# A three-stage pipelined layer (state-space scan, then experts): new orders on all engines, other PSUM banks, a second product buffer, and a down router over four column groups

**Profiler page.** The page is one execution under the profiler, slowest core; times in us unless marked ns, Lnnn a source line. Parts: engine busy times, 40 slices in busy tenths (PEclk is TensorE's granted clock), DMA queues, the critical chain, the costliest instruction groups (busy, mean ns, idle before and its releaser), DMA issues.

```text
span 864.5 us, 40979 instructions
## 1 busy us (share of the span) xinstructions
PE 639.8 (74%) x19040; PEld 551.5 (64%) x19040; DVE 496.2 (57%) x1259; ACT 346.1 (40%) x551; POOL 29.7 (3%) x48
## 2 busy tenths in 40 slices
PE   4247567886789768886788868797789867786676
PEld 1135465776668765686767865677657866685675
DVE  4876877574756648474757567574756656431010
ACT  2502343545345343453445253443444352422322
POOL 2000000000000000000000000000000000000000
PEclk9567678797888988698889878998886988999668
DMA  8300220022100410012100410012101100011000
GB/s 234 72 1 3 57 56 3 4 67 42 22 3 3 99 28 3 4 48 55 28 3 3 99 19 13 4 48 57 28 13 42 38 16 17 4 39 29 3 2 16
DMA packets 70575, 28.69 MB, mean 33 GB/s; under 512 B 53328, under 2 KB 65792, under 8 KB 70144
## 3 DMA queue, kind: packets, MB, share of 16 engines
q1 hardware_dynamic: 70400, 26.02, 13.3%
HBM read 11.33 MB, written 6.29 MB: 20 GB/s over the span
## 4 chain that ended last, share of the span: by engine, by line
PE 66%; DVE 16%; issue 11%; ACT 5%; POOL 1%; ACTq 0%; DVEq 0%; POOLq 0%
PE bank L1091 64%; PE bank L1099 2%; ACT t L546 1%; DVE arena L827 1%; DVE cv L742 1%; ACT wx L529 1%; DVE xn L695 1%; ACT t L538 1%; DVE stats L664 1%; DVE tmp L895 1%; DVE arena L893 1%; DVE arena L894 1%; DVE tmp L892 1%; DVE arena L896 1%; DVE arena L891 1%
## 5 line engine op out<-in xcount | busy, mean ns | idle before, releaser
L529 ACT ACTIVATE wx<-bank 128x512 f32<-128x512 f32 x128 | 76.2, 597 | 127.0 <-PE bank L1091 127.0
L1091 PE MATMUL bank<-hot_u,tab 128*32 128x64 f32 x4096 | 78.6, 245 | 37.6 <-issue 31.9
L1091 PEld LDWEIGHTS bank<-hot_u,tab 128*32 128x32 f32 x4096 | 73.5, 127 | 42.6 <-issue 42.4
L1091 PE MATMUL bank<-wx,t 128*32 128x32 f32 (+1 forms) x2048 | 66.8, 240 | 35.2 <-ACT t L546 17.3
L1091 PEld LDWEIGHTS bank<-wx,t 128*32 128x32 f32 (+1 forms) x2048 | 59.2, 150 | 40.5 <-issue 38.3
L538 ACT ACTIVATE t<-bank,im_row 128x512 f32<-128x512 f32 x64 | 40.5, 683 | 98.3 <-PE bank L1091 98.3
L1091 PE MATMUL bank<-hot_d,tab 128*64 128x64 f32 x2048 | 74.0, 239 | 3.8 <-DVE hot_d L641 3.8
L1091 PEld LDWEIGHTS bank<-hot_d,tab 128*64 128x64 f32 x2048 | 71.0, 154 | 5.3 <-issue 4.7
L1000 DVE TENSOR_TENSOR bank<-bank,bias_u 128x512 f32<-128x512 f32 x32 | 22.3, 698 | 86.4 <-PE bank L1091 86.2
L1091 PE MATMUL bank<-wdn,hs 64*32 64x64 f32 x2048 | 66.3, 225 | 2.1 <-ACT hs L551 1.5
L1091 PEld LDWEIGHTS bank<-wdn,hs 64*32 64x32 f32 x2048 | 64.1, 137 | 4.5 <-issue 3.6
(11 more groups left out here) (181 smaller groups left out, 975.9 us busy)
## 6 DMA issues: line engine op xcount, KB each, us to landing
arena<-cv SPq DMA_DIRECT2D x128, 64.0 KB, 2.0
xin<-in_L_attn_x SPq DMA_DIRECT2D x8, 256.0 KB, 3.1
tab<-in_expert_tables SPq DMA_DIRECT2D x1, 2048.0 KB, 9.7
wdn<-in_w_down SPq DMA_DIRECT2D x2, 1024.0 KB, 16.7
x_scratch<-x SPq DMA_DIRECT2D x8, 256.0 KB, 2.6
x_scratch<-xn SPq DMA_DIRECT2D x8, 256.0 KB, 3.0
xh<-x_scratch SPq DMA_DIRECT2D x16, 128.0 KB, 2.9
res<-x_scratch SPq DMA_DIRECT2D x32, 64.0 KB, 2.5
```

What stands on the lines that cost most here:

```text
L529: A.activation(wx[:, :, g * SLOTS:(g + 1) * SLOTS], bank[SEL_BANKS[layer][n % 4]][:].rearrange("p (o n) -> p n o", n=TOK), ACT.Copy).then_ ...
L1091: return T.matmul(o, l, r, start=start, stop=stop)
```

**Timings so far.**

- time, median of 3 runs: 866.96 us (865.04 to 871.4)
- profiled execution: its own time: 866.17 us
- profiled execution: span in the trace: 864.5 us
- TensorE matmul, busy: 639.8 us (74%), 19,040 instructions
- TensorE weight load, busy: 551.5 us (64%)
- VectorE, busy: 496.2 us (57%)
- ScalarE, busy: 346.1 us (40%)
- mean granted TensorE clock: 0.83
- chain that ended last: PE 66%, DVE 16%, issue 11%, ACT 5%
- down router: matmuls of `wdn` and `hs`: 66.3 us busy, 2,048 instructions

**Task.**

```python
x = x + attn(layernorm(x))     # projections, conv of 4 taps, silu, gated complex scan in chunks of 64, RMS norm, out projection
x = x + ffn(layernorm(x))

# ffn: two layers of this, with an exact gelu between them; tokens of 32x32 values (1,024 of them)
def kmoe(x_flat, W_router, A, B, scale, bias, ...):
    logits = x_flat @ W_router.T            # 64 experts; W_down has 64 x 4096 values
    vals, idx = top_k(logits, 2)
    probs = softmax(vals)
    xs = x_flat.reshape(-1, d_in1, d_in2)   # up: 32x32 -> 64x64, down: 64x64 -> 32x32
    Y = einsum('nkoi,nij,nkpj->nkop', A[idx], xs, B[idx])
    return einsum('nkop,nk->nop', Y, probs).reshape(...) * scale + bias
```

**Change tried.** TensorE: the eight groups of up selection run in one piece; the transposes of the first norm go to bank 7 and stand ahead of those of x; the pieces of the up products stand elsewhere between the scan's; both parts of the down router stand together, followed by the sums of squares, a folding matmul, the output projection and the gates; both halves of the first down products run ahead of the second ones. The down router writes four groups of 32 partitions: each sums half of the 64 products for one half of the tokens; ScalarE copies the result out (`down_logits`) and a matmul with `fold` adds the halves. The second half of the down products has banks (7, 2) and a half of `t12` of its own. The wait for the stored result (`out_sb`) stands ahead of group 3 of up selection alone. ScalarE's and VectorE's orders follow; `exponents` stand ahead of `phases`, and `exponentials` ahead of `second_products`.

```diff
+        fold = sb("fold", [P, TOK])
+        lgd = sb("lgd", [P, E])
-        t12 = sb("t12", [P, 2, 512])
+        t12 = sb("t12", [P, 2, 2, 512])
-        lo, sn, cs, dd, ep, dm, em = th, om, kk, ang, ang, rr, rr
+        lo, sn, cs, dd, ep, dm, em = th, om, kk, th, th, rr, rr
-        SEL_BANKS = ((4, 5, 6, 7), (6, 7, 4, 5))
+        SEL_BANKS = ((4, 5, 7, 6), (6, 7, 4, 5))
+        T2_BANKS = ((4, 5), (7, 2))
...
@@ ScalarE
-                A.activation(xnT[:], bank[0][:], ACT.Copy).then_inc(s["xnT"], 1)
+                A.activation(xnT[:], bank[7][:], ACT.Copy).then_inc(s["xnT"], 1)
...
-                    if g == 1:
-                        act.wait_ge(s["t2_used"], j + 1)
-                    A.activation(t12[:, t], bank[4 + t][:], ACT.Copy).then_inc(s["t2_in"], 1)
+                    A.activation(t12[:, g, t], bank[T2_BANKS[g][t]][:], ACT.Copy).then_inc(s["t2_in"], 1)
+            def down_logits(j):
+                act.wait_ge(s["lgd_ps"], j + 1)
+                A.activation(lgd[:], bank[4][:, 0:E], ACT.Copy).then_inc(s["lgd_in"], 1)
...
+                if f is not None:
+                    down_logits(f)
+                if a is not None:
+                    damping(a)
+                    conv_silu(a, 1)
                     gate(a, 0)
                     gate(a, 1)
-                    damping(a)
-                    conv_silu(a, 1)
                     conv_silu(a, 2)
...
@@ VectorE
+                V.tensor_tensor(fold[:], ident[:, 0:TOK], ident[:, TOK:2 * TOK], ALU.add).then_inc(s["zeros"], 1)
...
             def one_pass(a, b, f):
                 if b is not None:
                     turned(step, b)
+                if a is not None:
+                    first_norm(step, a)
+                    first_rows(a)
+                if b is not None:
                     scaled_x(b, 0)
                     scaled_x(b, 1)
-                if a is not None:
-                    first_norm(step, a)
-                if b is not None:
                     state_queries(step, b)
-                if a is not None:
-                    first_rows(a)
...
+                if b is not None:
+                    mean_square(b)
+                if a is not None:
                     conv(step, a, 2)
+                if f is not None:
+                    down_router(step, f)
                 if b is not None:
                     residual(b)
+                if f is not None:
+                    turned_hots(f, 1, 0)
+                    weighted(step, f, 1)
+                if b is not None:
                     second_norm(step, b)
                 if f is not None:
-                    down_router(step, f)
+                    turned_hots(f, 1, 1)
...
@@ TensorE
+                if layer == 0 and g == 3:
+                    pe.wait_ge(s["out_sb"], j)
+                    apart(pe)
...
-                    pe.wait_ge(s["out_sb"], j)
...
-                for f in range(part * F2 // 2, (part + 1) * F2 // 2):
-                    for t in range(2):
-                        rows_ = slice(t * F1, (t + 1) * F1)
-                        ins = mm(bank[4][t * HALF:(t + 1) * HALF, 0:E], hs[rows_, :, f], wdn[rows_, f],
-                                 f == 0, f == F2 - 1)
+                for f in range(part * F2 // 4, (part + 1) * F2 // 4):
+                    for q in range(2):
+                        for t in range(2):
+                            rows_ = slice(t * F1, (t + 1) * F1)
+                            out_ = slice((2 * q + t) * HALF, (2 * q + t + 1) * HALF)
+                            ins = mm(bank[4][out_, 0:E], hs[rows_, :, q * F2 // 2 + f], wdn[rows_, q * F2 // 2 + f],
+                                     f == 0, f == F2 // 2 - 1)
+            def down_folded(j):
+                pe.wait_ge(s["zeros"], 10)
+                pe.wait_ge(s["lgd_in"], j + 1)
+                mm(bank[4][0:TOK, E:2 * E], fold[:], lgd[:]).then_inc(s["lgf_ps"], 1)
...
             def one_pass(a, b, f):
                 if f is not None:
-                    up_choose(f, (0, 1, 2, 3))
+                    up_choose(f, (0, 1, 2, 3, 4, 5, 6, 7))
                 if b is not None:
                     end_keys(b, 0)
                     end_keys(b, 1)
+                if a is not None:
+                    first_norm(a)
+                if b is not None:
                     x_turned(b, 0)
                     x_turned(b, 1)
-                if f is not None:
-                    up_choose(f, (4, 5, 6, 7))
-                if b is not None:
                     general_path(b)
-                if a is not None:
-                    first_norm(a)
                 if f is not None:
                     up(f, 0)
                 if a is not None:
                     projections(a)
+                if f is not None:
+                    up(f, 1)
                 if b is not None:
                     scores(b)
                 if f is not None:
-                    up(f, 1)
+                    up(f, 2)
                 if b is not None:
                     updates(b)
-                if f is not None:
-                    up(f, 2)
-                if b is not None:
                     outputs_within(b, a)
                 if f is not None:
                     up(f, 3)
...
                 if f is not None:
                     down_router(f, 0)
+                    down_router(f, 1)
+                if b is not None:
+                    squares_summed(b)
+                if f is not None:
+                    down_folded(f)
+                if b is not None:
+                    projected(b)
                 if a is not None:
                     gates(a)
-                if b is not None:
-                    projected(b)
-                if f is not None:
-                    down_router(f, 1)
-                    down_choose(f, (0, 1, 2, 3))
+                if f is not None:
+                    down_choose(f, (0, 1, 2, 3, 4))
...
                 if f is not None:
                     down_first(f, 0)
+                    down_first(f, 1)
+                if b is not None:
+                    turned_hot(b + 1, "probs", "up_hot_ps", bank[1][0:E, 256:256 + 2 * TOK])
+                if f is not None:
                     down_second(f, 0)
-                    down_first(f, 1)
-                if b is not None:
-                    turned_hot(b + 1, "probs", "up_hot_ps", bank[1][0:E, 256:256 + 2 * TOK])
-                if f is not None:
                     down_second(f, 1)
```

More of the change, by code:

```diff
@@ L212, in block_kernel @@
                  "up_hot up_hot_ps up_hot_in scr xs_in xr_in sel_ps w_in t1_ps t1_in "
-                 "h_ps h_bias res_bias h_in lgd_ps dn_hot dn_hot_ps dn_hot_in ddiff dpexp dprobs "
-                 "t2_ps t2_in t2_used y2_ps out_sb stored dv fv "
+                 "h_ps h_bias res_bias h_in lgd_ps lgd_in lgf_ps dn_hot dn_hot_ps dn_hot_in ddiff dpexp dprobs "
+                 "t2_ps t2_in y2_ps out_sb stored dv fv "
                  "dt_in flag gen_sel gen_x_ps gen_prod gen_y_ps "
@@ L537, in first_products @@
                         act.wait_ge(s["h_ps"], j * NH + g)
-                    A.activation(t12[:, t], bank[4 + t][:], ACT.Identity, scale=im_row[:, 0:1]).then_inc(s["t1_in"], 1)
+                    A.activation(t12[:, 0, t], bank[4 + t][:], ACT.Identity, scale=im_row[:, 0:1]).then_inc(s["t1_in"], 1)
             def second_products(j, g):
@@ L559, in one_pass @@
                 if f is not None:
-                    chosen(f, 0, (0, 1, 2, 3))
+                    chosen(f, 0, (0, 1, 2, 3, 4, 5, 6, 7))
                 if b is not None:
@@ L563, in one_pass @@
                     end_keys(b, 1)
-                if f is not None:
-                    chosen(f, 0, (4, 5, 6, 7))
                 if a is not None:
@@ L600, in one_pass @@
                     chosen(f, 1, DOWN_ORDER[0:4])
+                if f is not None:
+                    chosen(f, 1, DOWN_ORDER[4:5])
                 if b is not None:
@@ L603, in one_pass @@
                 if f is not None:
-                    chosen(f, 1, DOWN_ORDER[4:8])
+                    chosen(f, 1, DOWN_ORDER[5:8])
                 if b is not None:
                     up_probs(b)
+                if a is not None:
+                    exponentials(a)
                 if f is not None:
@@ L611, in one_pass @@
                     sines(a)
-                    exponentials(a)
             passes(act, one_pass)
@@ L625, in _, with top2 @@
             dve.wait_ge(s["selfs"], 12)
[L627 to L631, removed]
+            def top2(step, i, layer, logits):
+                hot_made, diff = ((s["up_hot"], s["diff"]), (s["dn_hot"], s["ddiff"]))[layer]
                 apart(dve)
@@ L639, in top2, with turned_hots, weighted @@
                 V.tensor_tensor(pr[:, 0:1], top[:, 1:2], top[:, 0:1], ALU.subtract).then_inc(diff, 1)
[L640 to L646, removed]
+            def turned_hots(i, layer, w):
```

(81 more changed lines are left out.)

**Predicted.** TensorE was taken to set the pace. Router 38 us plus waits 40 us made 78 us; less 25 us given back to issue gaps, a gain of 53 us: 814 us forecast, range 785 to 845.

**Effect.** Change in run time: -3.4%.

| | before | after |
|---|---|---|
| median | 867.52 us (865.04 to 871.4, 4 runs) | 837.83 us (835.31 to 841.39, 4 runs) |
| ratio | | 0.966 (95% interval 0.960 to 0.971) |
| profiled execution: own time, span | 866.17 us, 864.5 us | 841.39 us, 839.6 us |
| TensorE matmul, busy | 639.8 us | 611.9 us |
| TensorE idle (span less busy) | 224.7 us | 227.7 us |

The change is faster by 3.4%.

The account below looks back on a forecast made before the run.

Parts of the forecast that it names:

- TensorE sets the pace: Where the change acts, TensorE's matmuls are 66% of the chain that ended last, VectorE 16%, unexplained issue time 11%.
- The issue gaps give 25 us back: TensorE's issue time, 68.6 us in 55 gaps, sits in the densest matmul stretches; denser, more continuous work loses 25 us there.
- The router falls by 4.8 us a pass, 38 us in all: Down router's 256 instructions on four column groups: 9.1 to about 4.3 us a pass, gaining 38 us in all.
- Copy and folding matmul are hidden behind the sums of squares: The down router's added copy and folding matmul lie behind the sums of squares, which TensorE does meanwhile.
- 40 us of waits go: TensorE's waits: second products and down router's one-hot rows 20 us, normalized rows 10 us, stored result about 10 us.
- VectorE's late state queries are mostly hidden: VectorE waits for x's transposes before the state queries: some microseconds a pass, mostly hidden.
- The strongest way to slower, 886 us: Router gains 0, late state queries cost 49 us over seven passes, issue 10 us more, against 40 us of waits removed.

**Why the prediction was right in direction and range, and its gain nearly twice too large.**

The forecast was 814 us, a gain of 53 us, in a range of 785 to 845 us; it came to 837.8 us, a gain of 29.7 us, near the upper end. The main cause of the outcome: TensorE had less work (29.8 us less in the down router) and waited less for other engines (41.3 us less), but 44.3 us of this came back as gaps in which it had no instructions, because its dense stretches use up 256 instructions in about 2.0 us and get the next 256 only about 3.8 us after the last. With up selection in half as many matmuls of the same columns (which leaves out half of the selection), the changed kernel took 792.1 us instead of 837.8 us, and the gaps ahead of up selection fell from 49.4 to 9.4 us.

- **TensorE sets the pace.** Right: the gain came out of its busy time and its waits.
- **The issue gaps give 25 us back.** Right that they would; the size was the largest miss of the sum: 44.3 us (55.6 to 99.9 us; 33.5 us by the profile's labels, which count 13.0 us of waits for the stored result as issue in the kernel before and 2.2 us of another wait in the kernel after). The gaps were treated as a loss in proportion, while the runs show a pace of 3.3 to 4.5 us for 256 instructions, and what a dense stretch does faster than that (1.99 us of up selection at the full clock) is paid up to it. Ahead of up selection, which was put in one piece, they rose from 18.9 to 47.2 us, in the router from 0.6 to 9.2 us. With up selection in two pieces around the end keys (32 matmul instructions of 128 columns) the kernel took 830.9 us, so that putting it in one piece probably costs some 7 us; the difference is at the edge of what the runs can tell.
- **The router falls by 4.8 us a pass, 38 us in all.** The mechanism held, the size did not. Its matmuls over four column groups took 36.5 us, 4.6 us a pass, close to the 4.3 us forecast. But the starting point was mis-sized: the forecast took one pass at 9.1 us, while the group of the whole run says 66.3 us for eight passes, 8.3 us each. The pass that was read had its first half at a granted clock of 0.71 (5.17 us); two passes later this half took 3.90 us at 1.00. So the term was 29.8 us instead of 38. In time the new router is worth less still: with the old one put back the changed kernel took 848.8 us, 8 to 11 us more, as 15.1 us of gaps went with it, and alone in the kernel before the new one brought 8 to 11 us (859.9 us), as the copy and the folding matmul then stand bare and cost 10.2 us and the clock was lower.
- **Copy and folding matmul are hidden behind the sums of squares.** Right in the changed kernel: TensorE waited 0.4 us for the copy in all.
- **40 us of waits go.** 41.3 us did, and that these two are so close is luck. The waits that it named fell by 67.9 us: the stored result by 18.0 us instead of 10, the normalized rows by 23.0 instead of 10, the second products and the down router's one-hot rows by 17.1 + 9.8 = 26.9 instead of 20. Against them stand, on balance, some 27 us of others that came or grew and that the sum did not price: ScalarE's tanh 7.3 us, the state queries 5.4 us more, the weighted one-hot rows 4.6 us more, and smaller ones.
- **VectorE's late state queries are mostly hidden.** Right: 8.3 us of waits in eight passes, 2.9 us before.
- **The strongest way to slower, 886 us.** It did not come: the router kept a part of its gain, and the wait for the state queries grew by 5.4 us instead of 49. Its direction was right in one point: the gaps did grow with density, and by more than the forecast had.

In the sum of the forecast, then, the gaps missed by 19 us, the router by 8 and the waits by 1, all but the last against the gain; with 1.9 us more of other busy time that is the whole distance between 53 us and the 24.9 us by which the two traces differ.

The Trainium skill's page "Runtime: NRT & Kernel Launch", in its section "Instruction fetch mechanics", says that instructions are refilled in blocks of 16 KiB, 256 instructions. The traces agree: 2.47 MB in 151 packets of 16,384 bytes, 16 packets fewer with 4,096 instructions fewer, and gaps at whole blocks of 126 to 128 matmuls with as many loads. The page also says that this fetch is hidden because issue is slower than the refill; here the measurement differs and decides: starts 3.61 us apart for 1.99 us of matmuls.

The pace is not the transfer alone: of the 3.3 to 4.5 us from block to block the packet takes 0.9 to 1.4 us, and the rest is the time until it starts and the time from its end to the next matmul. What stays open: why the fetch does not start earlier in a dense stretch, and what lowered the clock with the new router alone.

**What to carry to other kernels.**

Count TensorE's instructions as well as its columns. Where small matmuls ran four at a time in a long stretch, 128 of them with their weight loads took 3.3 to 4.5 us, at either level of the clock, and a faster form of them buys only what lies above that. Behind slow work a dense stretch has a start: 226 selection matmuls ran in 3.43 us without a gap behind 28 large ones. So put slow pieces (large matmuls, transposes) between dense ones rather than the dense ones in a row, and give each matmul more moving columns; and look for issue gaps at even counts of instructions before pricing a denser order. An issue gap that stands off that count may be a wait under the wrong label: see whether what the kernel waits for there ended just before. Price a step by its group's total over all passes, not by one pass of the timeline.

**What was not expected of the hardware.**

- The pace of TensorE's instructions: 3.3 to 4.5 us from start to start in the 22 whole blocks of up selection (256 instructions each) in the changed kernel, 3.8 us in the middle, with one packet of 16,384 bytes in each. Most had 1.99 us of matmuls; two ran mostly at the lower clock level (granted clock 0.54 and 0.51), with 3.52 and 3.64 us of matmuls, and took 3.74 and 4.02 us. These two blocks lost little or nothing by the lower clock.
- The order of ScalarE's functions moved a table load into the path. With the exponentials ahead of the sines, a load stands before tanh, and the projections wait 1.21 us for it in a pass. ScalarE's timeline of the kernel after:

```profile
421.19 1.28 ACT L452 ACT_TABLE_LOAD   x1
422.48 0.59 ACT L452 ACTIVATE arena<-bank 48x512 f32<-48x512 f32 x1
```

In the kernel before the same tanh follows without a load:

```profile
433.55 1.26 ACT L538 ACTIVATE t<-bank,im_row 128x512 f32<-128x512 f32 x2 [1.31 <-PE bank L1091]
435.42 0.59 ACT L449 ACTIVATE arena<-bank 48x512 f32<-48x512 f32 x1 [0.61 <-PE bank L1091]
```
